# Short identity products in TensorE's waits of the first group of a Perceiver layer

**Trace summary.** How to read it: one execution, slowest core, us unless ns; L and a number is a source line. 1 busy time by engine, 2 the same in 40 slices (tenths; PEclk the granted TensorE clock), 3 DMA queues, 4 the chain that set the end, 5 groups by cost and what they waited for, 6 DMA issues and landing times.

```text
span 1377.8 us, 26640 instructions
## 1 busy us (share of the span) xinstructions
PE 1275.2 (93%) x8320; PEld 839.6 (61%) x8321; DVE 1033.0 (75%) x2246; ACT 886.8 (64%) x1434; POOL 218.8 (16%) x265
## 2 busy tenths in 40 slices
PE   5898999999999999999999789999999999999990
PEld 5767668677696686876966544555555555555540
DVE  5675777877877778768676668878787878787875
ACT  3577776676777776767777245666666666666650
POOL 1001002021020020210200221212121212121102
PEclk9999999999999999999999899999999999999995
DMA  9436246164372451642715991862626265511104
GB/s 364 151 115 237 95 144 224 65 223 156 110 252 86 155 211 65 236 158 98 252 62 187 361 358 36 311 247 78 247 79 245 80 243 196 192 23 23 23 9 129
DMA packets 71107, 224.77 MB, mean 163 GB/s; under 512 B 5718, under 2 KB 5956, under 8 KB 64916
## 3 DMA queue, kind: packets, MB, share of 16 engines
q1 hardware_dynamic: 64704, 210.03, 41.9%
q0 software_dynamic: 6336, 14.24, 5.0%
q10 hardware_dynamic: 28, 0.01, 0.0%
HBM read 177.78 MB, written 46.48 MB: 163 GB/s over the span
## 4 chain that ended last, share of the span: by engine, by line
PE 60%; issue 18%; DVE 9%; DMA 6%; ACT 3%; POOL 2%; SPq 0%; ACTq 0%; DVEq 0%; POOLq 0%
PE bank L748 6%; PE bank L749 6%; PE bank L750 6%; PE bank L728 6%; PE bank L729 6%; PE bank L730 6%; PE bank L1648 5%; PE bank L738 3%; DMA w_halves<-moe_w 2%; PE bank L1632 2%; DMA w_halves<-arena 2%; PE bank L1694 2%; PE bank L1683 2%; PE bank L1686 2%; PE bank L1707 2%
## 5 line engine op out<-in xcount | busy, mean ns | idle before, releaser
L1648 PE MATMUL bank<-moe_w 128*128 128x257 f32 x768 | 189.6, 384 | 0.0
L1648 PEld LDWEIGHTS bank<-moe_w 128*128 128x128 f32 x768 | 137.6, 191 | 18.7 <-ACT moe_w L1059 0.9
L728 PE MATMUL bank<-moe_w,arena 128*128 (+1 forms) x368 | 139.5, 379 | 0.7 <-DVE arena L591 0.7
L729 PE MATMUL bank<-moe_w,arena 128*128 (+1 forms) x368 | 139.5, 379 | 0.0
L730 PE MATMUL bank<-moe_w,arena 128*128 (+1 forms) x368 | 139.5, 379 | 0.0
L476 ACT ACTIVATE wosT<-moe_w,now_v_act 128x1024 f16 (+1 forms) x92 | 100.7, 1141 | 27.2 <-PE bank L750 27.2
L1066 ACT ACTIVATE moe_w<-bank,cols,ugain 128x512 f32<-128x512 f32 x96 | 74.6, 777 | 62.6 <-PE bank L1695 61.8
L546 DVE SCALAR_TENSOR_TENSOR arena<-bank,now_b,arena 128x512 f32<-128x512 f32 x92 | 68.9, 749 | 52.4 <-PE bank L730 48.2
L1291 DVE TENSOR_TENSOR moe_w<-bank,moe_w 128x512 f16<-128x512 f32 (+1 forms) x96 | 65.4, 688 | 48.7 <-ACT moe_w L1080 46.4
L421 POOL DMA_INDIRECT acc_rows<-arena,job_idx x23 | 36.7, 1597 | 393.8 <-DVE arena L623 393.8
L469 ACT ACTIVATE arena<-bank,now_h 128x512 f16<-128x512 f32 x92 | 63.5, 691 | 50.8 <-PE bank L738 35.2
(11 more groups left out here) (272 smaller groups left out, 3118.7 us busy)
## 6 DMA issues: line engine op xcount, KB each, us to landing
moe_w<-in_L_ffn_w_dram SPq DMA_DIRECT2D x46, 1024.0 KB, 6.3
moe_w<-w_halves SPq DMA_DIRECT2D x8, 4096.0 KB
moe_w<-in_L_ffn_w_dram SPq DMA_DIRECT2D x8, 4096.0 KB
w_halves<-moe_w SPq DMA_DIRECT2D x48, 512.0 KB, 3.9
arena<-in_ctx_dram SPq DMA_DIRECT2D x32, 384.0 KB
arena<-in_L_ffn_w_dram SPq DMA_DIRECT2D x10, 1024.0 KB, 5.1
blocks<-in_L_ffn_w_dram SPq DMA_DIRECT2D x8, 1024.0 KB, 4.8
arena<-in_L_ffn_b_dram SPq DMA_DIRECT2D x8, 1024.0 KB
```

Source lines behind the costliest of these rows:

```text
L728: nc.tensor.matmul(bank[fb % 2][:, :], xT_low[:, k, :], high, start=(k == 0), stop=False)
L729: nc.tensor.matmul(bank[fb % 2][:, :], xT_high[:, k, :], high, start=False, stop=False)
L1648: last = nc.tensor.matmul(bank[h][:, 0:KEYS], qkT[:, c, b, h * P:(h + 1) * P], cnT[:, b % 2, c, :], start=(c == 0), stop=(c == KC - 1))
```

**Old kernel.**

| what | value |
|---|---|
| time, median of 3 runs | 1377.63 us (1376.15 to 1378.84) |
| the profiled execution | 1379.4 us, span 1377.8 us |
| busy share of the span | PE 93%, DVE 75%, ACT 64%, POOL 16% |
| chain that ended last | PE 60%, issue 18%, DVE 9%, DMA 6%, ACT 3% |
| granted clock of TensorE, 34 to 40 us | 0.72 |
| granted clock of TensorE, 55 to 60 us | 0.66 |
| granted clock of TensorE, 97 to 124 us | 1.00 |
| VectorE busy, 50 to 55 and 55 to 60 us | 3.91 and 4.57 of 5 us |
| DMA busy share, 10 to 45 us | 1.02 to 1.07 |

**Reference program.**

```python
# x: 32 x 32 x 512, ctx: 32 x 257 x 384, float32
x = x + xattn(layernorm(x), ctx)      # 16 heads of 64: q from x, k and v from layer_norm(ctx), softmax, @ Wo
x = x + attn(layernorm(x))            # 16 heads of 32, q = k = v = x @ W_qkv.T, softmax, @ W_o.T
x = x + moe(layernorm(x))             # 8 experts, 512 -> 2048 -> 512, gelu, top 2 by a softmax gate, layer norm behind
```

**Patch.** Products of 128 columns of the identity in float16 are added to TensorE's program at six places: 32 ahead of the wait for the columns of g and b, 20 ahead of the wait for Wq, 36 behind the second call of `qk_proj`, 16 and 40 ahead of two fills of the scores' turn, 10 and 22 around the turn of the next x ahead of the first Wo product. They are written to bank 1 or to `BK`, at times when nobody reads these banks. A wait for `cols_ok` stands ahead of the first ones that go to `BK`.

```diff
+            def keep_short(n, into):
+
+                for _ in range(n):
+                    nc.tensor.matmul(into[:, 0:P], ident16[:, 0:P], ident16[:, 0:P], start=True, stop=True)
+
...
                 for i in range(QK_PAIRS):
                     if do_a:
                         qk_proj(g, i)
+                    if isinstance(g, int) and g == 0 and i == 1:
+                        pe.wait_ge(cols_ok, 1)
+                        keep_short(36, BK)
...
                         if do_a and b == 0 and h < 3:
                             ct_fill(tp(g, ("ct", 1, h)), GB * g + 1, 1, h)
+                        if isinstance(g, int) and g == 0 and b == 1 and h in (0, 2):
+                            keep_short(16 if h == 0 else 40, BK)
                         if do_a and b >= 1 and h < 3:
                             pt_fill(g, b - 1, h)
...
                     o_proj(g, 0)
                     o_proj(g, 1)
+                if isinstance(g, int) and g == 0:
+                    keep_short(10, BK)
                 if nxt:
                     xn_fill(tp(g, "xn"), 2 * (g + 2))
+                if isinstance(g, int) and g == 0:
+                    keep_short(22, BK)
...
             pe.wait_ge(ident_ok, 1)
+            keep_short(32, bank[1])
             pe.wait_ge(cols_in, 64)
             nc.tensor.transpose(BK[:, 0:2 * KD + 2 * KC], col_rows, ident[0:2 * KD + 2 * KC, 0:2 * KD + 2 * KC]).then_inc(cols_full, 1)
             xn_fill(0, 2)
+            keep_short(20, bank[1])
             pe.wait_ge(wq_in, 16)
             body(0, True, False, True)
```

**Effect.** Change in run time: -0.27%.

The changed kernel took 1374.22 us (median of 9 runs, 1372.98 to 1376.26) where the kernel before took 1378.28 us beside it (9 runs): ratio 0.9973, 95% interval 0.9963 to 0.9984. That is 4.06 us less.

What follows compares the result with a forecast made beforehand. TensorE was taken to bound the first group; three slow stretches summed to 5.15 us, of which about 4 us was kept for VectorE, the loads and the fills' ends: 1377.6 - 4.0 = 1373.6 us, range 1371.0 to 1378.0.

Steps and rivals of the forecast that it cites:

- TensorE sets the pace of the first group, and an earlier start carries to the end: First group: the rest mostly waits for TensorE up to 56 us; the loop behind has it over 90% busy, carrying gains through.
- The q projection gives back 2.1 us: First group's first q projection: 64 products took 9.40 us, the second group's 7.31; coming warm could save 2.1 us.
- The 64 query products lose 1.35 us and the products behind the longer wait 1.7 us: After the 2.33 us wait, 5.47 us should be 4.1; after the 2.61 us wait, 0.7 and 1.0 us more are lost.
- The last two fills bring nothing, since the clock there stays 1.00: Around the first Wo product: the last two fills stand where the granted clock stays 1.00 and bring nothing.
- Part of the 5.15 us is lost to VectorE: From 50 to 60 us VectorE is busy for 8.5 of 10 us, so not all of the 5.15 us carries through.
- It ends slower if a short product costs 0.11 us: In the waits of 2.33 and 2.61 us, fills would take 4.1 and 4.6 us, giving about 1380 us; chance of slower 0.11.

**Why the prediction was right in its time, and where it was not.**

The time was forecast at 1373.6 us, 4.0 us less; it was 1374.22 us, 4.06 us less (ratio 0.9973, interval 0.9963 to 0.9984; a second series gave 0.9975). **The main cause is TensorE's clock in the first group: with the fills the real products between 28 and 97 us find it at 1.00, where without them stretches ran at 0.50, and the first q projection starts warmer.** Eight traces bear this out: two of each kernel, and one each with only the head fills (the 32 and 20 ahead of the first q projection), with only the middle fills (36, 16 and 40, from the query products to the scores), without the last two (10 and 22), and with 100 products too many in the wait of 2.33 us. The stretch from the first query products to the output projection (the 96 products that started at 97.28 us before) took 64.27 to 64.30 us in each of the four with the middle fills at their size, and 66.93, 65.46 and 65.47 us in the three without: 1.7 us on average. The stretch from the start to the first query products took 30.35 to 31.13 us in the three traces without the head fills and 27.87 to 28.87 us in the five with them, 2.25 us less on average. Together 3.9 us, about the measured time.

That the forecast came so near is in part luck. Of the 5.15 us that it summed up, 1.15 were taken off by judgement, for VectorE, the loads and the ends of the fills. What brought the sum down more was another thing: the loss of 1.35 us in the 64 query products, summed as sure, came in one trace of three and so was worth 0.5 us on average.

- **"TensorE sets the pace of the first group, and an earlier start carries to the end": right.** With 100 fills more in one wait the stretch to the output projection grew by 5.3 us and the kernel by 5.2 us against the whole change, give or take 2.4. Behind the second group's first scores all eight traces need 1243.3 to 1244.9 us, whatever went before.
- **"The q projection gives back 2.1 us": about right.** It took 9.40 to 10.19 us in the traces without head fills and 7.38 to 8.32 us with them. In the profiled pair the gain at the first query products was 1.76 us: 1.97 us in the projection, less 0.20 us by which the 20 fills, still at half pace (2.34 us; in the execution without the last two fills they took 1.28), delayed its start.
- **"The 64 query products lose 1.35 us and the products behind the longer wait 1.7 us": the step that failed.** It took one trace's falls for the kernel's. In a second trace of the kernel before, and in the one with only the head fills, the 64 products took 4.02 us behind the same wait (2.33 and 2.32 us), without any fill in it: that loss, 1.46 us up to the end of the wait of 2.61, came in one trace of three. Behind the wait of 2.61 us the clock fell to 0.50 in all three, but the way from there to the output projection was only 1.2 us longer than with the fills, not 1.7. So the middle fills saved 2.6 us against the first trace and 1.2 us against the other two, not a fixed 3.05.
- **"The last two fills bring nothing, since the clock there stays 1.00": no gain was seen, but the reason did not hold.** In two of the five traces without them the clock fell and the Wo products took 8.83 us in place of 7.14. But there the wait that follows some 10 us later, ahead of the second group's query products, shrank to 0.15 and 0.79 us, from 1.9 to 2.3 us in the other three. With everything but these two fills the kernel took 1375.14 us, ratio 0.9977 (0.9966 to 0.9988), not apart from the whole change; two such intervals would hide a difference of up to 2 us.
- **"Part of the 5.15 us is lost to VectorE": right in the profiled pair.** The stretch behind the wait of 2.61 us gave 1.2 us where 1.7 had been summed, where ScalarE's and VectorE's copies of the turned probabilities (0.59 and 0.70 us) then ended last, in place of TensorE's score products; no run took these copies away. The loads, saturated to 45 us, took nothing that shows: up to there the pair gained 1.97 us in the q projection and 1.46 us behind the wait of 2.33, near the 2.1 and 1.35 summed.
- **"It ends slower if a short product costs 0.11 us": fell.** Behind running products 36 fills took 2.18 us, 0.061 us each, and ended inside the wait of 2.33 us; the 40 took 2.40 us in the one of 2.61. At the start of the kernel a fill did cost 0.112 us (32 in 3.60 us), but there they ended at 6.5 us, ahead of the next real product.

Why a wait ends in a fall in one execution and not in the next stays open: it was seen, not steered, as no run moved one wait to find where the clock falls. The Trainium skill, "TensorE: Matmul & The Clock Gate", section "What's actually happening", says that the window of activity behind the gate runs freely and does not start anew with a kernel. The two traces of the kernel before fit this without proving it: the same waits, with falls near 36, 56 and 125 us in one, near 55 and 106 us in the other.

**What to carry to other kernels.**

A stretch of TensorE at half clock in one trace is a risk of the wait ahead of it, not a fixed cost: take a second trace before putting a price on it, and price the waits together. Here the clock fell behind the unfilled wait of 2.61 us in three traces of three, behind that of 2.33 in one of three, behind that of 2.35 ahead of the Wo products in two of five, and behind the one of 1.22 us in none of three, so that the 16 fills there are not shown to bring anything. A wait on the critical path can be filled with products that nobody reads for as long as they end inside it: with the 36, 16 and 40 of the middle the way through the waits of 2.33, 1.22 and 2.61 us took 23.69 to 23.70 us, as it did without them where the clock had not fallen, and 100 too many cost their full 5.3 us. In the first microseconds the granted clock may read 1.00 while the products run at half pace; count products per microsecond there.

**What the runs showed of the hardware.**

At the start the profile's granted clock can't be trusted in this case: the first traces of both kernels show 1.00 from 11.4 to 16.4 us, where 26 products ran before and 46 after. The Trainium skill, "TensorE: Matmul & The Clock Gate", section "Seeing it yourself", says that the trace's records of the gate have been observed to be unreliable; these traces agree. With 100 fills more, where a fall was recorded early, the windows (PE alone, granted clock behind the busy time) show the two paces side by side:

```profile
11.00:13.00 2.00, 2.00 (x9) 0.51 1.02 408
13.00:15.00 2.00, 2.00 (x20) 1.00 1.01 389
```

Nine products of the first q projection in 2 us at a granted clock of 0.51, twenty at 1.00, both with the loads saturated. The fills themselves took 0.112 us each at the start of the changed kernel (32 in 3.60 us) and 0.057 us each behind running products (136 in 7.77 us). The Trainium skill, "TensorE: Matmul & The Clock Gate", section "Wait — 56ns, not 53.3ns?", gives 106.7 ns cold and 55.6 ns warm for 128 columns; these two groups agree within 6%.

The other surprise is how evenly the protected stretch runs: 64.27, 64.28, 64.28 and 64.30 us in four executions of three programs. The fall behind the wait of 2.61 us is as even: 41.77 to 41.78 us from there to the output projection in three executions of two programs, 40.58 to 40.60 us in the five with the fills.
